# Five-layer graph attention on one core: four-head scores as VectorE dots from PSUM, leaky step with a bias, weights prepared inside the first turns

### What does this kernel compute?

```python
def gat_layer(x, mask, W, a_src, a_dst, bias, concat):
    xl = (x @ W).reshape(B, N, H, F)                      # H = 4, F = 256 in the first one
    asrc = jnp.einsum('bnhf,hf->bnh', xl, a_src)
    adst = jnp.einsum('bnhf,hf->bnh', xl, a_dst)
    e = jax.nn.leaky_relu(asrc[:, :, None, :] + adst[:, None, :, :], 0.2)
    e = jnp.where(mask[..., None], e, NEG_INF)
    attn = jax.nn.softmax(e, axis=1)
    out = jnp.einsum('bsdh,bshf->bdhf', attn, xl)
    ...                                                   # concat heads, or mean over heads
    return out + bias
h = jax.nn.elu(gat_layer(x, mask, W1, att_src1, att_dst1, b1, concat=True))
h = gat_layer(h, mask, W2, att_src2, att_dst2, b2, concat=False)
```

### What was edited?

The block `prepare_weights` goes. Its loads, copies, splits and dots stand as steps of the graph with `first` set, at places in each engine's turn, with buffers of the graphs (`x3`, `x2`, `a3_b`, `val3a`, `val3b`) as room. In layer 3 `score_rows`, `rows3`, `scores` and `sel_r` go: VectorE takes eight dots of 256 features from `ps_prod3a` and `ps_prod3b` into `s3`; TensorE turns four columns of `s3` into rows; the leaky step of ScalarE is four activations of 128 columns, with the other score as bias. The low parts `h4_lo_a` and `h4_lo_b` move to GpSimd. The order of the steps in each engine's turn, the tenants of the PSUM banks and the number of graphs in a turn (9 to 8) differ also.

```diff
-OLDEST = 8
+OLDEST = 7
...
-        prepare_weights(nc, (eye, noteye, half, eps, zero, sel_r, w_hi, w_lo, v3_r, (v0_b, v1_b, v2_b), a4_b, bias3, bias4),
-                        (w0, a0, w1, a1, wfc, afc, w3, as3, ad3, b3, w4, as4, ad4, b4, ident, sel))
...
@@ SyncE
+                if g0 and g0.first:
+                    sp.dma_start(x3[:], in_chunks(w0)).then_inc(w0_load_done, 16)
...
+                if g2 and g2.first:
+                    sp.wait_ge(pool_setup_done, 3)
+                    sp.wait_ge(v1_dots_done, 8)
+                    sp.dma_start(a3_b[:], in_chunks(w3)[:, 2:4, :]).then_inc(w3b_load_done, 16)
...
@@ TensorE
-                    score_rows().then_inc(rows3_sum_done, 1)
...
-                    pe.wait_ge(rows3_lo_done, g3.count())
-                    scores().then_inc(z3_sum_done, 1)
...
+                if g3:
+                    pe.wait_ge(dots3b3_done, g3.count())
+                    for h in range(H):
+                        mm = pe.transpose(ps_z3[:, h * P:(h + 1) * P], s3[:, g3.slot, h:h + 1].broadcast_to([P, P]), eye[:])
+                    mm.then_inc(z3_rows_done, 1)
...
@@ ScalarE
-                    act.activation(rows3[0:NR, :], ps_rows3[0:NR, 0:P], ACT.Copy).then_inc(rows3_hi_done, 1)
...
-                    act.activation(ps_z3[:], ps_z3[:], ACT.Prelu, alpha=SLOPE).then_inc(leaky3_done, 1)
+                    for h in range(H):
+                        ins = act.activation(ps_z3[:, h * P:(h + 1) * P], ps_z3[:, h * P:(h + 1) * P], ACT.Prelu, bias=s3[:, g3.slot, H + h:H + h + 1], alpha=SLOPE)
+                    ins.then_inc(leaky3_done, 1)
...
@@ GpSimd
+                    pool.tensor_tensor(h4_lo_a[:], val3a[:], h4_hi_a[:].bitcast(F32), ALU.subtract).then_inc(h4a_lo_done, 1)
...
+                if g0 and g0.first:
+                    pool.wait_ge(act_setup_done, 1)
+                    pool.tensor_tensor(w_lo[0][:, 0:4, :], x3[:], w_hi[0][:, 0:4, :].bitcast(F32), ALU.subtract).then_inc(pool_setup_done, 1)
...
@@ VectorE
-                    dve.scalar_tensor_tensor(out=h4_lo_b[:], in0=ps_mix3b[:], scalar=-1.0, in1=h4_hi_b[:].bitcast(F32), op0=ALU.add, op1=ALU.subtract)
...
-                    dve.tensor_tensor(rows3[LOROW:LOROW + NR, :], ps_rows3[0:NR, 0:P], rows3[0:NR, :].bitcast(F32), ALU.subtract).then_inc(rows3_lo_done, 1)
...
+                    dve.tensor_tensor_reduce(val3a[:, 0 * FH:1 * FH], ps_prod3a[:, 0 * FH:1 * FH], a3_b[:, 0, 0 * FH:1 * FH], 1.0, 0.0, ALU.mult, ALU.add, s3[:, g4.slot, 0:1]).then_inc(dots3a0_done, 1)
...
+                if g4:
+                    dve.wait_ge(dots3b2_done, g4.count())
+                    dve.tensor_tensor_reduce(val3b[:, 1 * FH:2 * FH], ps_prod3b[:, 1 * FH:2 * FH], a3_b[:, 1, 3 * FH:4 * FH], 1.0, 0.0, ALU.mult, ALU.add, s3[:, g4.slot, 7:8]).then_inc(dots3b3_done, 1)
...
+                if g0 and g0.first:
+                    dve.wait_ge(a0_load_done, 16)
+                    dve.wait_ge(w0_load_done, 16)
+                    score_vectors(x3, (x2[:, 0, :], x2[:, 1, :]), (val3a[:], val3b[:]), v_f[0], v0_dots_done)
```

More of the change, by code:

```diff
@@ L29, in __init__ @@
         self.ring = index % 4
+        self.first = index == 0
     def ring_of(self, back):
@@ L470, in turn @@
                         sp.wait_ge(mask_nat_done, g0.count(back=2))
-                    sp.dma_start(adj_i[:, g0.slot, :], g0.row(adj)).then_inc(adj_load_done[g0.ring], 16)
-                if g8:
-                    sp.wait_ge(out_sum_done, g8.count())
-                    sp.dma_start(g8.row(out), x3[:, g8.ring, :]).then_inc(out_store_done[g8.ring], 16)
+                    sp.dma_start(adj_i[:, g0.slot, :], g0.row(adj)).then_inc(adj_load_done[g0.slot], 16)
+                if g1 and g1.first:
+                    sp.dma_start(bias3[:], in_all_partitions(b3, HF)).then_inc(b3_load_done, 16)
@@ new lines, in turn @@
+                if g2 and g2.first:
+                    sp.dma_start(a4_b[:, 1, :], in_all_partitions(ad4.rearrange("h f -> (h f)"), F)).then_inc(rows4_loaded, 16)
+                if g4 and g4.first:
+                    sp.dma_start(a3_b[:, 0, :], in_all_partitions(as3.rearrange("h f -> (h f)"), HF)).then_inc(rows3_loaded, 16)
+                if g2 and g2.first:
+                    sp.wait_ge(pool_setup_done, 5)
+                    sp.dma_start(a3_b[:].rearrange("p k n -> p (k n)").rearrange("p (c n) -> p c n", n=F), in_chunks(w4)[:, 0:4, :]).then_inc(w4a_load_done, 16)
@@ new lines, in turn @@
+                if g0:
+                    if g0.has_past(2):
+                        sp.wait_ge(x1_sum_done, g0.count(back=2))
+                    sp.dma_start(x0[:, g0.slot, :], g0.row(x)).then_inc(x_load_done[g0.slot], 16)
+                if g0 and g0.first:
+                    sp.dma_start(x2[:], a0.rearrange("n x -> x n").broadcast_to([P, 2 * F])).then_inc(a0_load_done, 16)
+                if g5 and g5.first:
+                    sp.dma_start(a4_b[:, 0, :], in_all_partitions(as4.rearrange("h f -> (h f)"), F)).then_inc(rows4_loaded, 16)
@@ new lines, in turn @@
+                if g7:
+                    sp.wait_ge(out_sum_done, g7.count())
+                    sp.dma_start(g7.row(out), x3[:, g7.ring, :]).then_inc(out_store_done[g7.ring], 16)
+                if g0 and g0.first:
+                    sp.dma_start(a3_b[:].rearrange("p k n -> p (k n)").rearrange("p (c n) -> p c n", n=F), in_chunks(w1)).then_inc(w1_load_done, 16)
+                if g2 and g2.first:
+                    sp.wait_ge(pool_setup_done, 6)
+                    sp.dma_start(a3_b[:].rearrange("p k n -> p (k n)").rearrange("p (c n) -> p c n", n=F), in_chunks(w4)[:, 4:8, :]).then_inc(w4b_load_done, 16)
@@ L477, in _ @@
+                if g3 and g3.first:
+                    sp.wait_ge(pool_setup_done, 7)
+                    sp.dma_start(a3_b[:, 1, :], in_all_partitions(ad3.rearrange("h f -> (h f)"), HF)).then_inc(rows3_loaded, 16)
             in_turns(B, turn)
@@ L482, in _, with in_all_rows @@
         def _(pe):
[L483 removed]
+            def in_all_rows(dst, v, k):
                 for c in range(C):
[L485 to L493 removed]
+                    mm = pe.transpose(dst[:, c * P:(c + 1) * P], v[:, c, k:k + 1].broadcast_to([P, P]), eye[:])
                 return mm
@@ new lines, in turn @@
+            def turn(g0, g1, g2, g3, g4, g5, g6, g7):
+                if g0 and g0.first:
+                    pe.wait_ge(consts_loaded, 48)
+                    pe.wait_ge(consts_loaded, 48)
+                    for c in range(C):
+                        mm = pe.matmul(ps_vfc[:, 2 * c:2 * c + 2], h3[0:O, c * P:(c + 1) * P], afc_f[:], start=True, stop=True)
+                    mm.then_inc(pe_setup_done, 1)
+                if g0 and g0.first:
+                    pe.wait_ge(v0_dots_done, 8)
+                    pe.wait_ge(consts_loaded, 48)
+                    in_all_rows(ps_v0b, v_f[0], 1)
+                if g0 and g0.first:
+                    in_all_rows(ps_v2b, v_f[2], 1)
+                if g0 and g0.first:
+                    in_all_rows(ps_v0a, v_f[0], 0).then_inc(pe_setup_done, 1)
+                if g0 and g0.first:
+                    in_all_rows(ps_v2a, v_f[2], 0)
+                if g0:
+                    if g0.has_past(1):
+                        pe.wait_ge(mask_self_done, g0.count(back=1))
+                    pe.transpose(ps_mask[:, 0:P], m_le0[:], eye[:]).then_inc(mask_turn_done, 1)
@@ L559, in turn @@
                 if g4:
                     pe.wait_ge(att3_copy_done, g4.count())
+                    if g4.has_next(2):
+                        pe.wait_ge(x2_sum_done, g4.count(back=-2))
+                    for f in range(C):
+                        mm = pe.matmul(ps_mix3a[:, f * P:(f + 1) * P], val3a[:, f * P:(f + 1) * P], att3[:, 0 + f // 2, :], start=True, stop=True)
+                    mm.then_inc(mix3a_done, 1)
+                if g4:
+                    if g4.has_past(1):
+                        pe.wait_ge(max4_done, g4.count(back=1))
@@ L664, in turn @@
                     mix(ps_y2, att_hi2, att_lo2, val_hi2, val_lo2).then_inc(mix2_done, 1)
-                if g3:
-                    product(ps_prod3b, hT_hi3, hT_lo3, 3, w_hi[3], w_lo[3], 3, 1, C).then_inc(prod3b_3_done, 1)
+                if g0:
+                    pe.wait_ge(attn0_done, g0.count())
+                    if g0.first:
+                        pe.wait_ge(act_setup_done, 5)
+                    for c in range(C):
+                        mm = pe.matmul(ps_mixT0[:, c * P:(c + 1) * P], h0[:, c * P:(c + 1) * P], sc0[:], start=True, stop=True)
+                    mm.then_inc(mixT0_done, 1)
+                if g4:
+                    pe.wait_ge(h4b_lo_done, g4.count())
+                    product(ps_prod4, h4_hi_b, h4_lo_b, 0, w_hi[4], w_lo[4], 4, 0, C4)
+                if g1:
+                    pe.wait_ge(attn1_done, g1.count())
+                    pe.transpose(ps_att1[:, 0:P], sc1[:], eye[:]).then_inc(att1_turn_done, 1)
+                if g4:
```

(175 more changed lines are left out.)

825 lines of the change are left out of this document (333 added, 492 removed).

### What did one profiled run look like?

How to read it: one execution, slowest core, us unless ns; L and a number is a source line. 1 busy time by engine, 2 the same in 40 slices (tenths; PEclk the granted TensorE clock), 3 DMA queues, 4 the chain that set the end, 5 groups by cost and what they waited for, 6 DMA issues and landing times.

```text
span 3321.4 us, 56190 instructions
## 1 busy us (share of the span) xinstructions
PE 3217.2 (97%) x17824; PEld 2669.4 (80%) x17824; DVE 2597.2 (78%) x8295; ACT 2466.9 (74%) x6412; POOL 1501.5 (45%) x2828
## 2 busy tenths in 40 slices
PE   1799999999999999999999999999999999999997
PEld 1688888888888888888888888888888888888886
DVE  6578878878878878878878878878878878878875
ACT  2577777777777777777777777777777777777774
POOL 3344444444444444444444444444444444444442
PEclk7899999999999999999999999999999999999999
DMA  3000000000000000000000000000000000000000
GB/s 133 14 23 26 23 26 26 22 26 25 23 26 25 23 26 26 22 26 26 23 26 26 23 26 26 23 26 26 22 26 26 22 27 25 23 26 26 22 21 16
DMA packets 59719, 89.20 MB, mean 27 GB/s; under 512 B 6464, under 2 KB 22976, under 8 KB 59424
## 3 DMA queue, kind: packets, MB, share of 16 engines
q1 hardware_dynamic: 59424, 85.62, 7.8%
HBM read 52.04 MB, written 33.55 MB: 26 GB/s over the span
## 4 chain that ended last, share of the span: by engine, by line
PE 96%; DVE 1%; ACT 1%; POOL 0%; issue 0%; DMA 0%; SPq 0%; DVEq 0%
PE ps_bank L498 22%; PE ps_bank L500 22%; PE ps_bank L499 22%; PE ps_bank L515 4%; PE ps_bank L672 4%; PE ps_bank L562 3%; PE ps_bank L573 3%; PE ps_bank L503 2%; PE ps_bank L486 2%; PE ps_bank L504 2%; PE ps_bank L505 2%; PE ps_bank L553 2%; PE ps_bank L522 2%; PE ps_bank L493 2%; PE ps_bank L659 1%; PE ps_bank L491 1%
## 5 line engine op out<-in xcount | busy, mean ns | idle before, releaser
L891 POOL TENSOR_TENSOR sb_val_lo<-sb_h,sb_val_hi 128x512 fp32r<-128x512 f32 x128 | 164.8, 1288 | 812.0 <-ACT sb_val_hi L804 812.0
L498 PE MATMUL ps_bank<-sb_w_hi,sb_hT_hi 128*128 128x512 f32 x1024 | 434.3, 424 | 0.0
L498 PE MATMUL ps_bank<-sb_w_hi,sb_mix_hi 128*128 128x512 f32 x1024 | 429.4, 419 | 1.6 <-DVE sb_mix_lo L1076 1.4
L499 PE MATMUL ps_bank<-sb_w_lo,sb_mix_hi 128*128 128x512 f32 x1024 | 407.1, 398 | 0.0
L500 PE MATMUL ps_bank<-sb_w_hi,sb_mix_lo 128*128 128x512 f32 x1024 | 406.4, 397 | 0.0
L500 PE MATMUL ps_bank<-sb_w_hi,sb_hT_lo 128*128 128x512 f32 x1024 | 405.7, 396 | 0.0
L499 PE MATMUL ps_bank<-sb_w_lo,sb_hT_hi 128*128 128x512 f32 x1024 | 404.0, 395 | 0.0
L1093 DVE TENSOR_TENSOR sb_hT_lo<-ps_bank,sb_hT_hi 128x512 fp32r<-128x512 f32 x128 | 88.6, 692 | 379.6 <-ACT sb_hT_hi L725 379.6
L853 POOL TENSOR_TENSOR sb_h<-sb_x,sb_h 128x512 f32<-128x512 f32 x128 | 165.3, 1292 | 318.8 <-ACT sb_h L717 318.8
L709 ACT ACTIVATE sb_h<-ps_bank 128x512 f32<-128x512 f32 x128 | 76.7, 599 | 217.1 <-PE ps_bank L500 217.1
L498 PE MATMUL ps_bank<-sb_w_hi,sb_h_hi_b 128*128 128x512 f32 x512 | 232.7, 455 | 0.0
(11 more groups left out here) (194 smaller groups left out, 10407.8 us busy)
## 6 DMA issues: line engine op xcount, KB each, us to landing
sb_x<-in_x SPq DMA_DIRECT2D x128, 256.0 KB, 2.6
out<-sb_x SPq DMA_DIRECT2D x128, 256.0 KB, 2.2
sb_adj_i<-in_adj SPq DMA_DIRECT2D x128, 64.0 KB, 1.7
setup_w<-in_w SPq DMA_DIRECT2D x2, 2048.0 KB, 17.5
setup_w<-in_w SPq DMA_DIRECT2D x2, 1024.0 KB, 9.3
setup_a<-in_a SPq DMA_DIRECT2D x2, 512.0 KB, 6.7
setup_a<-in_as SPq DMA_DIRECT2D x1, 512.0 KB, 10.7
setup_a<-in_ad SPq DMA_DIRECT2D x1, 512.0 KB, 12.0
```

The source lines that it names most:

```text
L498: pe.matmul(dst[:], a, wh[:, k, q * F:(q + 1) * F], start=(k == 0), stop=False)
L499: pe.matmul(dst[:], a, wl[:, k, q * F:(q + 1) * F], start=False, stop=False)
L891: pool.tensor_tensor(val_lo2[:], h2[:], val_hi2[:].bitcast(F32), ALU.subtract).then_inc(val2_lo_done, 1)
```

### How fast was the old version?

| what | value |
|---|---|
| time, median of 3 runs | 3320.06 us (3319.61 to 3322.35) |
| profiled execution: its own time | 3323.44 us |
| profiled execution: its span | 3321.4 us |
| PE busy | 3217.2 us (97%) |
| DVE busy | 2597.2 us (78%) |
| ACT busy | 2466.9 us (74%) |
| POOL busy | 1501.5 us (45%) |
| share of PE in the chain that ended last | 96% |
| each of the two DVE subtractions into `h4_lo_a`, `h4_lo_b` | 0.682 us, 128 times |

### What was expected?

The prediction took TensorE, busy 200 of 200 us, to bound the kernel: 3320 - 100 (TensorE's saving) - 30 (start) + 15 (new waits) = 3205 us, with 3165 to 3260 us in 8 of 10 cases.

### Faster or slower?

Change in run time: +2.4%.

The changed kernel takes 3401.51 us (median of 4 runs, 3399.2 to 3402.89), the kernel before beside it 3321.2 us: a ratio of 1.0239, with a 95% interval from 1.0223 to 1.0255. It is slower by 80 us; 3205 us had been forecast.

What follows compares the result with a forecast made beforehand.

Steps and rivals of the forecast that it cites:

- TensorE's saving, about 0.8 us per graph: In TensorE's stream: score rows (0.56 us) and scores (0.63) go, four transposes (about 0.4) come; roughly 100 us over 128 graphs.
- The start, 30 us: At the start, preparation moves among the first turns; of the 65 us before TensorE's first graph work, 30 count as gained.
- New waits of TensorE, 0.1 to 0.2 us per turn, 15 to 25 us: In each steady turn, TensorE newly waits on VectorE's fixed order and chains through ScalarE and GpSimd, 15 to 25 us.
- VectorE's added busy time (some 1.5 us per turn, near 90%): On VectorE per graph: eight dots come, three subtractions go; some 1.5 us more on 20.3, in a turn of about 24.
- the eight new dots at 0.41 us each: On VectorE, per graph: the eight dots the change adds were claimed to take about 0.41 us each.
- The way to a slower kernel that the prediction named, near 3380 us: VectorE's eight chained dots delay the scores' transposes and later steps, so its order sets the turn; 1.5 us more per turn.

### Why was the prediction wrong?

**The main cause.** In the changed kernel every turn, one step of the pipeline, closes through VectorE: TensorE's transpose of layer 1's scores (z1) waits until VectorE has worked from the minimum of the last product's scores (z4) to that of layer 0's (z0), and on that stretch a dot waits 0.68 us in the turn shown (110.7 us in all) for the store of an output, and so the dots run into a subtraction that was moved to GpSimd, which makes one of them last 1.76 us instead of 0.69. With a buffer of its own for the unused products, so that the wait stands where it holds nothing up, and nothing left out, the kernel takes 3242.15 us instead of 3401.51, faster than the 3322.83 of the kernel before beside it. With the wait kept and only the two subtractions that were moved to GpSimd cut to one column, it takes 3270.03 us.

**TensorE's saving, about 0.8 us per graph: right.** The four new transposes hold its stream for 0.36 us, the pieces removed had held it for 1.19: 0.83 us less. With three GpSimd subtractions narrowed to one column and the store wait taken out, a turn was 24.27 us, against 24.91 before, and about 0.2 us of it was still a wait for VectorE, ahead of the product that needs `hT_lo`, the low part of the input of layer 3.

**The start, 30 us: right in size.** TensorE's first work of a graph comes at 27.57 us in the changed kernel, not at 64.90, so 37 us earlier; but its first transpose of the last product's scores comes only 25 us earlier (139.4 us, not 164.1), so some of it is lost again while the pipeline fills. A turn of 24.91 us leaves 3321.2 - 128 x 24.91 = 133 us for start and end before; 3401.5 - 128 x 25.75 = 105 after. The 27 us between them are a remainder of the two totals and hang on the turn's mean, and the shorter pipeline (8 graphs in a turn, not 9) is in them too: the preparation was not moved alone.

**New waits of TensorE, 0.1 to 0.2 us per turn, 15 to 25 us: this step failed.** They cost 1.67 us per turn (a turn of 25.75 us, where 24.91 less the 0.83 saved would be 24.08), 214 us in 128 turns, and that is nearly the whole error: -106 at TensorE, -27 at start and end and +214 are the 80 that were measured, to 1 us. That the three add up proves nothing, since the 214 and the 27 are remainders of the same totals; but with the stretched dots and the store wait gone the turn fell by 1.48 of the 1.67 us, to 24.27. The step counted VectorE's added busy time (some 1.5 us per turn, near 90%) and took the free tenth for room. It did not follow the new order of the steps through VectorE from one transpose that TensorE waits for to the next, and so missed both the wait for the store and the stretched dots.

**The collision could be read before.** The prediction priced the eight new dots at 0.41 us each from a setup dot that ran alone, and rightly (0.41 in the changed kernel); what it left out is that older dots, with both operands in SBUF, would now run beside GpSimd. Another setup dot of the kernel before, of the same shape and with both operands in SBUF, ran beside GpSimd's weight split (timeline of the start; the row of GpSimd holds two subtractions in a row):

```profile
26.79 18.35 POOL L150 TENSOR_TENSOR sb_w_lo<-setup_w,sb_w_hi 128x4096 fp32r<-128x4096 f32 x2 [4.40 <-ACT sb_w_hi L134]
...
36.73 8.69 DVE L186 CUSTOM_DVE_ANT_0 setup_junk<-setup_w,setup_a 128x256 f32<-128x256 f32 x1
```

It took 8.69 us and ended 0.3 us after GpSimd (36.73 + 8.69 = 45.42, 26.79 + 18.35 = 45.14). The Trainium skill, page "SBUF — State Buffer", section "Who interferes with whom", has the rule: "only the shared port pair causes contention, and it's an exclusive lock"; its section "SBUF: two separate sides" counts a VectorE operation with two SBUF inputs among those that take the lock, against a GpSimd operation that reads SBUF. The traces agree: the dots of two SBUF tiles went from 0.69 to 1.76 and 1.66 us beside a GpSimd subtraction, while a score dot of one PSUM and one SBUF tile that started at 1519.51 kept its 0.41 beside one that ran from 1518.77 to 1520.51.

**The store wait came with the pipeline.** The first dot of layer 2 writes its product into the ring buffer of the output four graphs earlier. In the changed order that graph's output sum is in the same VectorE turn, 3.9 us ahead of the dot (1508.32 to 1512.25), and a store lands 3.2 us after its issue in the median; before, the sum was in the turn before, and VectorE waited for no store at that dot.

**The way to a slower kernel that the prediction named, near 3380 us, was half right.** VectorE's order did come to set the turn, as it said, but the prediction blamed the eight score dots, so that its size came near by luck. With these one column wide the kernel took 3401.51 us, the time of the full ones: they stand behind the z0 minimum, beside TensorE's own stretch, and most of the time they left free became a wait for GpSimd (204.7 us).

### What carries over to other kernels?

Where two engines with fixed orders feed each other once per turn, the turn is as long as the cycle between them, and an engine at 87% can set it: follow its order from one hand-over to the next, and ask of each step on it which wait or slower form is new. Work moved to GpSimd to relieve VectorE is priced together with the VectorE operations on two SBUF tiles that will run beside it. A result that nobody reads is best written to a place that nothing else waits for.

### What was not expected of the hardware?

A dot that starts just behind GpSimd's subtraction pays for nearly the whole of it, 1.06 us for 1.28 where it was 0.07 us behind. Another turn of the changed kernel, where GpSimd starts just ahead of the dot (timelines of GpSimd and of VectorE):

```profile
1409.27 1.28 POOL L924 TENSOR_TENSOR sb_h_lo_a<-sb_val3a,sb_h_hi_a 128x512 fp32r<-128x512 f32 x1 [1.66 <-ACT sb_h_hi_a L693]
```

```profile
1409.34 1.75 DVE L1232 CUSTOM_DVE_ANT_0 sb_x<-sb_h,sb_v_b 128x512 f32<-128x512 f32 x1
...
1411.02 0.68 DVE L1236 CUSTOM_DVE_ANT_0 sb_x<-sb_h,sb_v_b 128x512 f32<-128x512 f32 x1
```

GpSimd keeps its 1.28 us, the dot takes 1.06 more than alone and ends 0.54 us after GpSimd (1411.09 and 1410.55); the next dot is untouched. In the turn from 1505.63 on, GpSimd started while a dot was under way (1513.28, in the dot of 1512.99): that dot kept its 0.69, GpSimd took 1.54, and the next dot took 1.76 and ended again 0.54 after it (1515.36 and 1514.82). So who starts first goes through, and the mean of 1524 ns for L1236 over the run mixes two lengths, 0.69 and about 1.77. In the kernel with a buffer of their own for the products, the dots came 0.8 us earlier against GpSimd's subtraction (1517.26 and 1519.13, here 1512.25 and 1513.28), and none of the three was stretched at the same GpSimd work. The Trainium skill, page "SBUF — State Buffer", section "SBUF: two separate sides", says that the one that starts first has the ports for its whole instruction and the other fully blocks. The rows agree on who goes first; a dot that did nothing until GpSimd had ended would end its own 0.69 us after it, and both ended 0.54 after.
